# Macaron block on eight cores: the first chunks of the first feed-forward in another order

## The diff under test

Fewer idle turns stand ahead of z's first half and ahead of its second, and more after it. ScalarE casts Wg of unit 0 ahead of z. VectorE makes Wg's low part ahead of z's. TensorE makes the gates of chunks 0 and 1 together, first all that needs no low part of z, and then both up products. In unit boundaries the gate waits for Wg's low part alone and the up product for Wu's. In ScalarE's loop the casts of `FIRST_SPLITS` stand ahead of `high_h` of the same step.

```diff
-    IDLE_TURNS = [(26, 4, 4), (22, 3, 7)]
+    IDLE_TURNS = [(20, 2, 6), (22, 3, 7)]
...
+        low_first(0)
         low_z(0, 0)
-        low_first(0)
         low_z(0, 1)
         low_first(1)
...
                 if c < NC:
                     gates(NC * f + c)
-                if c >= 1:
-                    high_h(NC * f + c - 1)
                 if f == 0 and c in FIRST_SPLITS:
                     for u, k in FIRST_SPLITS[c]:
                         split_high(u, k)
+                if c >= 1:
+                    high_h(NC * f + c - 1)
...
+        split_high(0, 0)
         high_z(0, 0)
-        split_high(0, 0)
         high_z(0, 1)
         split_high(0, 1)
...
-        def first_gate_up():
+        def first_gates_ups():
             pe.wait_ge(w_hi_done, 1)
             nc.tensor.matmul(psG[0], chunk(w_hi[0], 0), z_hi[:], start=True, stop=False)
+            pe.wait_ge(w_first, 1)
+            nc.tensor.matmul(psG[0], chunk(w_lo[0], 0), z_hi[:], start=False, stop=False)
+            nc.tensor.matmul(psG[1], chunk(w_hi[0], 1), z_hi[:], start=True, stop=False)
+            nc.tensor.matmul(psG[1], chunk(w_lo[0], 1), z_hi[:], start=False, stop=False)
             pe.wait_ge(z_lo_done, HALVES)
-            nc.tensor.matmul(psG[0], chunk(w_hi[0], 0), z_lo[:], start=False, stop=False)
-            pe.wait_ge(w_first, 1)
-            nc.tensor.matmul(psG[0], chunk(w_lo[0], 0), z_hi[:], start=False, stop=True).then_inc(g_done, 1)
+            nc.tensor.matmul(psG[0], chunk(w_hi[0], 0), z_lo[:], start=False, stop=True).then_inc(g_done, 1)
+            nc.tensor.matmul(psG[1], chunk(w_hi[0], 1), z_lo[:], start=False, stop=True).then_inc(g_done, 1)
             pe.wait_ge(w_hi_done, 2)
-            nc.tensor.matmul(psU[0], chunk(w_hi[1], 0), z_hi[:], start=True, stop=False)
-            nc.tensor.matmul(psU[0], chunk(w_hi[1], 0), z_lo[:], start=False, stop=False)
-            pe.wait_ge(w_first, 2)
-            nc.tensor.matmul(psU[0], chunk(w_lo[1], 0), z_hi[:], start=False, stop=True).then_inc(u_done, 1)
-
-        def gate_up(g, low_ready):
+            for g in range(2):
+                nc.tensor.matmul(psU[g], chunk(w_hi[1], g), z_hi[:], start=True, stop=False)
+                nc.tensor.matmul(psU[g], chunk(w_hi[1], g), z_lo[:], start=False, stop=False)
+                if g == 0:
+                    pe.wait_ge(w_first, 2)
+                nc.tensor.matmul(psU[g], chunk(w_lo[1], g), z_hi[:], start=False, stop=True).then_inc(u_done, 1)
+
+        def gate_up(g, low_ready, up_split=0):
...
             wait(pe, hid_done, g - 1)
+            wait(pe, w_split, up_split)
...
-                if g == 0:
-                    first_gate_up()
-                elif c < NC:
+                if c == 0:
+                    first_gates_ups()
+                elif 1 < c < NC:
                     if c % FC == 0:
-                        pe.wait_ge(w_split, lo_count(g // FC) - 1)
-                    gate_up(g, (z_lo_done, HALVES * (n + 1)) if c == 0 else None)
+                        pe.wait_ge(w_split, lo_count(g // FC) - 2)
+                    gate_up(g, None, lo_count(g // FC) - 1 if c % FC == 0 else 0)
```

## The computation

```python
def _L0_ffn_ref(x, Wg, Wu, Wd):            # 8 experts, all summed; 128 -> 512 -> 128
    def expert_step(acc, w):
        wg, wu, wd = w
        h = silu(x @ wg) * (x @ wu)
        return acc + h @ wd
...
x = x + 0.5 * _L0_ffn_ref(_layernorm(x), Wg, Wu, Wd)
x = x + _L0_attn_ref(_layernorm(x), ...)   # differential attention, 16 heads
x = x + 0.5 * _L0_ffn_ref(_layernorm(x), Wg, Wu, Wd)
```

## Baseline

| what | before |
|---|---|
| time, median of 3 runs | 325.17 us (324.65 to 352.44) |
| profiled execution, span of the slowest core | 322.4 us |
| TensorE / VectorE / ScalarE / GpSimd busy | 94 / 81 / 80 / 68% |
| granted TensorE clock, all cores | 1.000 |
| Wg of unit 0: issued, then to landing | 1.63 us, 3.8 us |
| first gate matmul (L921) starts | 8.59 us |
| ScalarE starts gate 0 (L774) | 10.15 us |
| first matmul of chunk 4, after a wait of 0.64 us for GpSimd's wu_lo | 15.14 us |
| last matmul of the first feed-forward | 76.62 us |

### One profiled run, no edit

One profiled execution on the slowest core, in us unless ns is written; L12 is line 12 of the kernel. 1 busy time (PEld: TensorE's weight loads), 2 busy tenths in 40 slices (PEclk: granted clock), 3 DMA queues, 4 the chain that ended last, 5 costly groups with the idle time before them and its releaser, 6 DMA issues.

```text
span 322.4 us, 5760 instructions; the slowest of 8 cores (321.4 to 322.4 us)
## 1 busy us (share of the span) xinstructions
PE 303.2 (94%) x1916; PEld 213.8 (66%) x1916; DVE 262.6 (81%) x499; ACT 256.9 (80%) x574; POOL 220.6 (68%) x207
## 2 busy tenths in 40 slices
PE   8999999999899899999889989899998999999995
PEld 8688788887556565555455555456557788888884
DVE  3896888986799999999999999898877666666663
ACT  2878888885589998999989999998873577777752
POOL 2545777794079899999999999989942435555510
PEclk9999999999999999999999999999999999999999
DMA  5585756430000020000110000000000003233001
GB/s 156 172 207 145 190 157 157 142 95 6 0 0 4 0 100 1 2 0 2 44 58 0 2 0 3 1 2 0 2 0 3 1 2 98 98 98 100 0 0 34
DMA packets 21535, 16.77 MB, mean 52 GB/s; under 512 B 3289, under 2 KB 17410, under 8 KB 21506
## 3 DMA queue, kind: packets, MB, share of 16 engines
q1 hardware_dynamic: 21506, 16.41, 18.1%
HBM read 16.14 MB, written 0.26 MB: 51 GB/s over the span
## 4 chain that ended last, share of the span: by engine, by line
PE 58%; DVE 18%; POOL 11%; ACT 8%; issue 3%; DVEq 0%; POOLq 0%; ACTq 0%
PE psA L35 9%; PE psA L36 8%; PE psA L39 8%; DVE neg_max L640 8%; PE psA L1025 5%; PE psT L35 5%; PE psT L39 5%; PE psT L36 5%; ACT e L836 4%; POOL e L479 3%; PE psO L1059 3%; DVE e L647 3%; POOL e L473 3%; PE psT L902 2%; POOL e L475 2%
## 5 line engine op out<-in xcount | busy, mean ns | idle before, releaser
L836 ACT ACTIVATE e<-psA,neg_max 128x512 f32<-128x512 f32 x128 | 87.6, 700 | 6.2 <-DVE neg_max L640 5.2
L640 DVE TENSOR_REDUCE neg_max<-psA 128x1 f32<-128x512 f32 x128 | 81.7, 678 | 4.4 <-PE psA L1025 4.1
L572 DVE TENSOR_TENSOR e<-psA,e 128x512 f32<-128x512 f32 (+1 forms) x68 | 44.8, 659 | 33.2 <-PE psA L39 27.7
L479 POOL TENSOR_TENSOR e<-e 128x512 f32<-128x512 f32 x48 | 64.1, 1336 | 5.6
L774 ACT ACTIVATE e<-psA 128x512 f32<-128x512 f32 (+1 forms) x68 | 38.9, 572 | 25.3 <-PE psA L39 23.3
L473 POOL TENSOR_SCALAR e<-e,recips 128x512 f32<-128x512 f32 x48 | 40.2, 837 | 11.5 <-DVE recips L644 11.2
L451 POOL TENSOR_TENSOR wd_lo<-raw_d,wd_hi 128x512 fp32r<-128x512 f32 x15 | 20.3, 1356 | 31.7 <-ACT wd_hi L758 31.7
L1025 PEld LDWEIGHTS psA<-k_hi,q_hi 64*128 64x128 f32 x128 | 12.0, 183 | 41.1 <-ACT e L836 30.2
L843 ACT ACTIVATE room<-psT 128x512 f32<-128x512 f32 x60 | 37.0, 617 | 2.3 <-PE psT L1047 2.2
L1025 PE MATMUL psA<-k_hi,q_hi 64*128 64x512 f32 x128 | 31.9, 494 | 5.6 <-ACT e L836 5.2
L1059 PE MATMUL psO<-room,v_sb 128*64 128x512 f32 x112 | 29.5, 615 | 3.4 <-DVE wqk_lo L663 3.4
(11 more groups left out here) (195 smaller groups left out, 734.8 us busy)
## 6 DMA issues: line engine op xcount, KB each, us to landing
raw_g<-in_L_ffn_Wg_dram SPq DMA_DIRECT2D x16, 256.0 KB, 3.0
raw_u<-in_L_ffn_Wu_dram SPq DMA_DIRECT2D x16, 256.0 KB, 3.5
raw_d<-in_L_ffn_Wd_dram SPq DMA_DIRECT2D x16, 256.0 KB, 4.2
room<-in_L_attn_Wq_dram SPq DMA_DIRECT2D x4, 256.0 KB, 6.7
room<-in_L_attn_Wk_dram SPq DMA_DIRECT2D x4, 256.0 KB, 6.9
room<-in_L_attn_Wv_dram SPq DMA_DIRECT2D x2, 256.0 KB, 5.3
room<-in_L_attn_Wo_dram SPq DMA_DIRECT2D x2, 256.0 KB, 5.4
x_a<-in_L_attn_X_dram SPq DMA_DIRECT2D x2, 128.0 KB, 2.8
```

Of the source, the lines that this page charges most:

```text
L479: nc.gpsimd.tensor_tensor(e1[:, i % E1], e1[:, i % E1], e2[:, i % E2], ALU.add).then_inc(probs_pool, 1)
L572: nc.vector.tensor_tensor(hid[:, g % 2, at], psU[g % 2][:, at], gate[:, g % 2, at], ALU.mult).then_inc(hid_done, 1)
L640: nc.vector.tensor_reduce(neg_max[:, i % E1, n:n + 1], psA[i % 2][:, n], axis=AX_X, op=ALU.max, negate=True).then_inc(max_done, 1)
L836: nc.scalar.activation(e, psA[i % 2][:, n], ACT.Exp, bias=neg_max[:, i % E1, n:n + 1], accum_out=sums[:, i % E1, n:n + 1]).then_inc(exp_do ...
```

## A guess before measuring

TensorE was taken as the limit from 17 to 75 us, so start savings are kept: 0.9 us from earlier low parts plus 0.7 us from chunk 4's gate, 1.6 us, giving 323.6 us, range 322.6 to 325.0 us.

## Measured

New time over old: 1.0318, so slower.

| | before | changed |
|---|---|---|
| time, median of 4 runs each | 324.93 us | 334.72 us (334.45 to 335.10) |
| ratio to before, 95% interval | | 1.0318 (1.0296 to 1.034) |
| span of the slowest core, profiled execution | 322.4 us | 333.3 us |
| mean granted TensorE clock of the cores | 1.000 | 0.906 to 0.910 |

A forecast was written before the change was run, and what follows sets the result against it.

The forecast's parts named there:

- The step that failed: From 17 to 75 us TensorE works without a gap, 45 matmuls in 10 us, so earlier first chunks keep their gain.
- The sum: Gains before the attention stage: 0.9 us from earlier low parts plus 0.7 us from chunk 4's gate, 1.6 us in all.
- The one way named to a slower kernel: Fewer turns with gaps keep TensorE slower through the first twelve matmuls: 2.8 us more, some 2 us not hidden, 325.9 us.
- the first real matmul starts at 7.8 us: At the start, twenty idle turns end near 5.8 us, z's second half sets the pace; 7.8 us instead of 8.59.
- gate 0 and GpSimd's low part of Wg: Wg's high cast ahead of z's: gate 0 finished near 9.2 us instead of 10.15, wg_lo starts near 10.9 instead of 11.87.
- the gate of chunk 4: In the first feed-forward it runs on wg_lo alone before wu_lo ends; its three matmuls, 0.70 us, leave the path.
- the up product of chunk 4: In the first feed-forward, after wu_lo ends near 14.2 us, it starts near 14.4 us instead of 16.1.

The follow-up runs named there:

- parts of the change: Changed kernel with old idle turns, 324.2 us; kernel before with new turns, 324.1 us; changed kernel with TensorE's old first order, 324.85, 343.94, 324.12, 334.46 us.
- two variants of it: Changed kernel with zeros for z in the first four chunks, 323.84 us; or with the first real matmul held for z's low parts and Wu's high part, 324.46 us.

## Review

### Why the prediction was wrong, and what of it was right

**The main cause of the measured outcome is TensorE's granted clock.** In the profiled execution of the kernel before it read 1.00 for the whole span. In the changed kernel's first job (a job is one set of executions on one chip) it fell to 0.81 between 12 and 16 us, depending on the core, and came back at about 175 us. At 0.81, TensorE made 40 matmuls in 10 us instead of 45, and the first feed-forward, which TensorE bounds, ended 7.35 us later (median of the cores, 83.83 against 76.48 us) although it was 0.6 us ahead at 15.5 us. The remaining 3 us came in the attention stage before the clock returned. The same job holds a direct comparison: in one of its executions cores 4 and 5 kept a clock of 0.998 and 1.000 and took 321.4 and 321.6 us, while the six others had 0.906 to 0.908 and took 331.9 to 332.7 us. A low clock of that length costs this program some 10.8 us.

**The low clock is not a property of the changed instructions alone.** Run unaltered in three later jobs, the changed kernel kept its full clock in 6 of 6 and 6 of 6 executions on two chips (323.83 and 323.65 us), and on a third chip both it and the kernel before had a lowered clock in every execution (332.95 and 334.12 us, seven and twelve of them). On all three chips the changed kernel is faster than the kernel before, by ratios of 0.9973, 0.997 and 0.9966, about 1 us. So the 3.2% are what the lowered clock cost in that job; compared at the same clock, the change makes the kernel 0.3% faster. Why the clock fell in all four executions of that job isn't shown (see what stays open).

**The step that failed** was that TensorE holds 45 matmuls in 10 us from 17 to 75 us, so that a saving at the start is simply kept. That rate was taken from one trace with the clock at 1.00 throughout, and it was carried over to a new execution as if the clock were part of the program. The sum that rested on it gave 323.6 us, with a range of 322.6 to 325.0 us, and a chance of 0.01 for a kernel slower by over 2%. The one way named to a slower kernel, a slow start of TensorE behind fewer idle turns that would cost 2.8 us within the first twelve matmuls, did not happen: on all cores the turns were 0.11 us apart when the first gate came, and its matmuls, from the second on, 0.23 us apart. (Its price was put at 325.9 us; 323.6 us and the 2 us that it calls not hidden make 325.6 us.) The margin was thin: in the first job the turns of core 6 went over to the faster rate at 7.55 us, 0.38 us ahead of its first gate matmul. In the measured times before stood one of 352.44 us beside two near 325 us. Its clock isn't on record, but three later executions of the kernel before, of 351.2 to 352.2 us, had cores at a mean of 0.82. It was a sign that this program has a slower outcome, and it was left out of the range.

**The terms of the sum** were mis-sized by where they were counted from, not by where they were to lead. Measured at the full clock as medians of eight cores, one profiled execution each, the kernel before against the changed kernel on the second chip:

- That the first real matmul starts at 7.8 us, 0.8 us earlier: it started at 7.66 us, but only 0.39 us earlier (before, the median is 8.05 us). The start of 8.59 us was that of the slowest core, where the 26 turns lasted from 1.56 to 7.11 us; on core 5 they ended at 6.04 us and its first matmul started at 7.53 us.
- That gate 0 and GpSimd's low part of Wg follow near 9.2 and 10.9 us, and the low part of Wu as well, all 0.9 us earlier: the first two came at 9.13 and 10.87 us, 0.48 and 0.45 us earlier, and the low part of Wu started 0.32 us earlier. The last is less because the low part of Wg now takes about 1.65 us up to the start of Wu's instead of 1.52 us.
- That the gate of chunk 4, done while GpSimd still makes the low part of Wu, takes 0.70 us off the path: the up product of chunk 4 started 0.85 us after the end of that low part before and 0.14 us after it now, which is 0.71 us. This term came true. A tenth of a microsecond of it is lost again, as the first matmul behind the wait stands 0.34 us ahead of the next one, not 0.23 us.
- That the up product of chunk 4 starts near 14.4 instead of 16.1 us: it started at 14.41 us, instead of 15.38 us. The 16.1 us was read off the chain of waits; on that same core the matmul started at 15.94 us.
- The sum was forecast as 1.6 us and came to 0.9 us at the first down product (15.19 against 16.07 us), 0.7 us at the end of the first feed-forward and 0.9 to 1.2 us in the whole time. The changed kernel's other three profiled executions have the first down product at 15.24, 15.41 and 15.46 us, so the gain there is 0.6 to 0.9 us.

On parts: with the new idle turns alone the kernel took 324.1 us (ratio 0.9977), with the old turns and the rest of the change 324.2 us (0.9983), both on one chip; the whole change had 0.997 there. Each part alone is worth some 0.2%. Whether the two add up is not shown: the interval of the whole, 0.9957 to 0.9982, overlaps those of the parts, 0.9967 to 0.9987 and 0.9973 to 0.9992. (The first down products, at 15.92 us with the turns alone and 16.04 us with the rest alone, are from one trace each.)

**What stays open.** In the first job the changed kernel had low clocks in four of four executions, and the one execution of the kernel before that ran beside it took 324.69 us. That the change makes a fall more likely on that chip at that hour is therefore not excluded. Where the clock was mixed, the counts don't decide it: 2 of 10, 2 of 10 and 2 of 4 for parts of the change and 0 of 19 for the kernel before in one job; 0 of 26 for the change and two variants of it and 3 of 21 for the kernel before in the next. With a third such job (0 of 6 and 1 of 10) that makes 6 of 56 for the change and its variants and 4 of 50 for the kernel before. A kernel with zeros in place of z for the first four chunks kept its clock in ten of ten, but so did the unaltered one on that chip, and so it isn't shown here that the fall depends on power.

The low level is neither of the clock's two levels, 1.2 and 2.4 GHz, but 0.81 of the upper one. The Trainium skill, "TensorE: Matmul & The Clock Gate", Part 1: The HAM clock gate, tells of a peak-current limiter that puts a die at 13/16 of 2.4 GHz, 0.8125, when three or more of its cores run dense matmuls; the clock records of these traces give the level as 0.8125, which agrees. That such a load is sure to bring that level does not: with all eight cores in the dense feed-forward, two chips stayed at 1.00 in 12 of 12 executions of the changed kernel. Nor does it take a whole die here: in one execution cores 4 and 5 kept their clock while cores 6 and 7 of the same die had 0.908.

### What to carry to other kernels

A granted clock of 1.00 in one trace is a condition, not a promise: where all cores run dense matmuls for tens of microseconds, price a second outcome with 40 matmuls where the trace has 45, and give it a chance, above all when one of the measured times before stands far above the rest. Judge a change of 1 us by pairs at the same granted clock, on more than one chip, and run the unaltered changed kernel again before hunting in its parts. Take the start of a stage from all cores, not from the slowest one, when it hangs on when data lands.

### What the runs showed of the hardware

- The granted clock falls in pairs of cores. In one execution cores 4 and 5 had 0.998 and 1.000 while 6 and 7 had 0.908; in others cores 2 and 3 alone had 0.91, or cores 0 and 1 alone 0.909. On the third chip the low stretches of cores 0 and 1 had the same lengths, 21.01, 13.64 and 11.64 us the first three, and those of cores 6 and 7 were 15.22 us each.
- How often it falls differs by chip and hour for the same kernel: the kernel before had it in 0 of 19, 1 of 10, 3 of 21 and 12 of 12 executions.
- Its length differs too, its depth does not: the clock records of the two profiled executions with a fall have the level 0.8125, for one stretch of 160 to 163 us in the first job and for stretches of 6 to 21 us on the third chip. The executions of 351.2 to 352.2 us, with means of 0.816 to 0.821 on their slowest cores, must have been at it for nearly the whole span, if it is the same level (an estimate from the means).
- It can come back within a stage whose TensorE is still over 90% busy: from 140 to 180 us the changed kernel's core 4 had a mean of 0.84, with TensorE busy for 39.03 of 40 us, and from 180 us on 1.00.
- A clock lower by 19% cost less than 19% of the matmul rate: the 512-column matmuls of the first feed-forward started 0.263 us apart instead of 0.231 us, which is 14% more, and the stage took 1.13 times as long.
- Identical idle turns of 128 columns started 0.213 us apart at first and 0.109 us later, as at the lower and the upper of the clock's two levels. The step came at another moment on each core, with nothing but such turns before it: at 4.5 us on core 5 and at 6.7 us on core 6 of the kernel before, so that 26 turns took 4.49 and 5.55 us. The trace's clock record opens at that very moment on each core (4.53 and 6.70 us); the profile's views show 1.00 for the time ahead of it, where nothing is recorded, and such a 1.00 is no reading.
